# A decoder layer on eight cores: zero-tile warm-up, first projections in three turns, and layer-norm roots by Sqrt

## The diff under test

Six things change. The warm-up matmuls multiply a zero tile that VectorE clears as its first instruction, and no longer wait for the identity; the filler ahead of the first query goes from 9 matmuls to 6. The first query and the first keys run as three turns over the four chunks, hi*hi, hi*lo and lo*hi, each with its own wait. The first weights come as two transfers, the query half first, and ScalarE splits the query half once that half is there. The roots of the first norm come from a Sqrt on ScalarE, a reciprocal and one Newton step on VectorE, with the table of Sqrt loaded at the start and one Exp on a single column after the values of tile 1. The roots' diagonal is made ahead of all four low parts of the value weights. And two chunks of the values of tile 1 stand ahead of the transposes of the other tokens, one between them and the matmul of the roots, and one behind that.

```diff
-FIRST_WAIT = 9
+FIRST_WAIT = 6
-        ln_std, scaled_eps = place("ln_std", [P, QT + 1], F32), place("scaled_eps", [P, 1], F32)
+        ln_std, scaled_eps = place("ln_std", [P, TT + 1], F32), place("scaled_eps", [P, 1], F32)
+        zeros = swap[:, 0:P]
...
-            head_weights(0)
+            sp.dma_start(wqk_raw[:, 0, 0, :], wqk_in[0, :, 0, :]).then_inc(s_first_in, 16)
+            sp.dma_start(wqk_raw[:, 0, 1, :], wqk_in[0, :, 1, :]).then_inc(s_wqk[0], 16)
...
+            def in_three_turns(dst, qk, tokens, x_parts, w_hi_done, w_lo_done):
+                parts = [(wh_hi[:, 0, qk, c * HD:(c + 1) * HD], wh_lo[:, 0, qk, c * HD:(c + 1) * HD],
+                          xT_hi[:, c, tokens], xT_lo[:, c, tokens]) for c in range(KC)]
+                pe.wait_ge(w_hi_done, 1)
+                pe.wait_ge(s_xt_hi, x_parts)
+                for c, (hi, lo, xhi, xlo) in enumerate(parts):
+                    pe.matmul(dst, hi, xhi, start=c == 0, stop=False)
+                pe.wait_ge(s_xt_lo, x_parts)
+                for c, (hi, lo, xhi, xlo) in enumerate(parts):
+                    pe.matmul(dst, hi, xlo, start=False, stop=False)
+                pe.wait_ge(w_lo_done, 1)
+                for c, (hi, lo, xhi, xlo) in enumerate(parts):
+                    last = pe.matmul(dst, lo, xhi, start=False, stop=c == KC - 1)
+                return last
...
-            def keep_clock(count, dst):
+            def keep_clock(count, dst, src=ident[:, :]):
                 for _ in range(count):
-                    pe.matmul(bank[dst][:, 0:P], ident[:, :], ident[:, :], start=True, stop=True)
+                    pe.matmul(bank[dst][:, 0:P], src, src, start=True, stop=True)
+            pe.wait_ge(s_zeros, 1)
+            keep_clock(WARM_UP, SA_BANK, zeros)
             pe.wait_ge(s_const, 2)
-            keep_clock(WARM_UP, SA_BANK)
...
             values(0, 0)
-            values(0, 1, range(1))
+            values(0, 1, range(2))
             transpose_x(2)
             transpose_x(3)
-            values(0, 1, range(1, KC))
+            values(0, 1, range(2, 3))
             rows_of_roots()
+            values(0, 1, range(3, KC))
             first_keys(True)
...
+            load_root_table()
+            deviations(range(QT), 1)
             hi_of_x(0)
             hi_of_x(1)
+            act.wait_ge(s_first_in, 16)
+            copy(wh_hi[:, 0, 0, :], wqk_raw[:, 0, 0, :], s_first_hi)
             act.wait_ge(s_wqk[0], 16)
-            copy(wh_hi[:, 0, 0, :], wqk_raw[:, 0, 0, :], s_first_hi)
             copy(wh_hi[:, 0, 1, :], wqk_raw[:, 0, 1, :], s_wqk_hi)
             for c in range(KC):
                 hi_of_value_weights(0, c)
             copy_values(0, 0)
+            deviations(range(QT, TT), 2)
             hi_of_x(2)
...
             copy_values(0, 1)
+            act.activation(ln_std[:, TT:TT + 1], scaled_eps[:, :], ACT.Exp)
...
+            def roots(tiles, count):
+                negative_variance(tiles, count)
+                guess, square, improve = root_steps(tiles, count)
+                in_turn(guess())
+                in_turn(square())
+                improve().then_inc(s_root, 1)
+            dve.memset(zeros, 0.0).then_inc(s_zeros, 1)
             own, others = range(QT), range(QT, TT)
-            means_of(own)
-            root_seed(own)
-            for factor in NEWTON[:-2]:
-                newton(own, factor)
+            means_of(own, 1)
+            roots(own, 1)
             lo_of_x(0)
             lo_of_x(1)
             lo_of_first_weights(0, s_first_hi, s_first_lo)
             lo_of_first_weights(1, s_wqk_hi, s_wqk_lo)
-            newton(own, NEWTON[-2], s_root)
-            lo_of_value_weights(0)
-            lo_of_value_weights(1)
             roots_on_diagonal(own)
-            lo_of_value_weights(2)
-            lo_of_value_weights(3)
-            means_of(others)
-            norm_root(others, s_root)
+            for c in range(KC):
+                lo_of_value_weights(c)
+            means_of(others, 2)
+            roots(others, 2)
             roots_on_diagonal(others)
```

More of the change, by code:

```diff
@@ L242, in decoder_layer @@
         s_wqk, s_wo, s_wv = [sem("s_wqk0"), sem("s_wqk1")], [sem("s_wo0"), sem("s_wo1")], [sem(f"s_wv{c}") for c in range(KC)]
-        s_const = sem("s_const")
+        s_const, s_zeros = sem("s_const"), sem("s_zeros")
         s_root, s_diag, s_rows, s_rope_t = sem("s_root"), sem("s_diag"), sem("s_rows"), sem("s_rope_t")
@@ L250, in decoder_layer @@
         s_ca = [sem("s_ca_vector"), sem("s_ca_scalar")]
+        s_first_in = sem("s_first_query_in")
         s_first_hi, s_first_lo = sem("s_first_query_hi"), sem("s_first_query_lo")
@@ L478, in values @@
                     last.then_inc(s_v, 1)
-            def first_query():
[L481 to L487, removed]
+            def in_three_turns(dst, qk, tokens, x_parts, w_hi_done, w_lo_done):
[12 more added lines that the diff above has]
+                return last
+            def first_query():
+                in_three_turns(bank[Q_BANK][:, 0:Q], 0, slice(0, Q), QT, s_first_hi, s_first_lo).then_inc(s_proj[0], 1)
             def first_keys(others):
-                pe.wait_ge(s_wqk_lo, 1)
-                pe.wait_ge(s_xt_lo, (QT, TT)[others])
                 tokens = slice(Q, S) if others else slice(0, Q)
[L493 to L496, removed]
+                last = in_three_turns(bank[K_BANK][:, tokens], 1, tokens, (QT, TT)[others], s_wqk_hi, s_wqk_lo)
                 if others:
@@ L847, in cross_exponentials, with deviations, load_root_table @@
                                accum_out=cross_sum[:, t:t + 1]).then_inc(s_cexp, 1)
+            def deviations(tiles, count):
+                n = slice(tiles[0], tiles[-1] + 1)
+                act.wait_ge(s_var, count)
+                act.activation(ln_std[:, n], ln_mv[:, n, 1], ACT.Sqrt, bias=scaled_eps[:, :], scale=ROOT_SCALE).then_inc(s_std, 1)
+            def load_root_table():
+                act.wait_ge(s_const, 4)
+                act.activation(ln_std[:, TT:TT + 1], scaled_eps[:, :], ACT.Sqrt)
+            load_root_table()
+            deviations(range(QT), 1)
             hi_of_x(0)
             hi_of_x(1)
+            act.wait_ge(s_first_in, 16)
+            copy(wh_hi[:, 0, 0, :], wqk_raw[:, 0, 0, :], s_first_hi)
             act.wait_ge(s_wqk[0], 16)
-            copy(wh_hi[:, 0, 0, :], wqk_raw[:, 0, 0, :], s_first_hi)
             copy(wh_hi[:, 0, 1, :], wqk_raw[:, 0, 1, :], s_wqk_hi)
@@ L933, in _ @@
             hi_of_last_context(1)
[L934 to L942, removed]
+            load_root_table()
+            deviations(range(QT), 3)
             copy_turned_x(TT + 1)
@@ L946, in _ @@
                 act.activation(xn[:, t, :], x[:, t, :], ACT.Identity, bias=ln_tmp[:, t:t + 1]).then_inc(s_x1_less, 1)
-            deviations(range(1), 2)
-            deviations(range(1, 2), 3)
+            deviations(range(1), 4)
+            deviations(range(1, 2), 5)
             hi_of_x(TT + QT)
@@ L988, in norm_moments, with negative_variance @@
                 return dve.bn_stats(ln_stats[:, t, half or 0, :], token_tile(t)[:, cols])
[L990 to L997, removed]
+            def negative_variance(tiles, count):
                 n = slice(tiles[0], tiles[-1] + 1)
-                var, root = ln_var[:, n], ln_rstd[:, n]
-                in_turn(dve.tensor_scalar(var, ln_mv[:, n, 1], EPS, None, ALU.add))
-                in_turn(dve.tensor_scalar(root.bitcast(I32), var.bitcast(I32), -0.5, RSQRT_SEED, ALU.mult, ALU.add))
@@ L1004, in newton, with root_steps @@
-            def newton(tiles, factor, done=None):
+                dve.wait_ge(s_var, count)
+                in_turn(dve.tensor_scalar(ln_var[:, n], ln_mv[:, n, 1], EPS, -1.0, ALU.add, ALU.mult))
+            def root_steps(tiles, count):
                 n = slice(tiles[0], tiles[-1] + 1)
[L1006 to L1017, removed]
@@ L1019, in norm_root, with guess, square @@
-            def norm_root(tiles, done=None):
-                root_seed(tiles)
-                for factor in NEWTON[:-2]:
-                    newton(tiles, factor)
-                newton(tiles, NEWTON[-2], done)
+                def guess():
+                    dve.wait_ge(s_std, count)
+                    return dve.reciprocal(ln_rstd[:, n], ln_std[:, n])
+                def square():
+                    for t in tiles:
+                        one = slice(t, t + 1)
+                        last = dve.scalar_tensor_tensor(out=ln_tmp[:, one], in0=ln_rstd[:, one], scalar=ln_var[:, one],
+                                                        in1=ln_rstd[:, one], op0=ALU.mult, op1=ALU.mult)
+                    return last
@@ L1025, in apply_norm, with improve @@
+                def improve():
+                    return dve.scalar_tensor_tensor(out=ln_rstd[:, n], in0=ln_tmp[:, n], scalar=3.0 / ROOT_SCALE,
+                                                    in1=ln_rstd[:, n], op0=ALU.add, op1=ALU.mult)
```

(21 more changed lines are left out.)

## The program it belongs to

```python
def reference(x, ctx, Wq, Wk, Wv, Wo, ...):
    x = x + attn(layernorm(x), Wq, Wk, Wv, Wo)   # 16 heads of 128, rope, causal softmax
    x = x + xattn(layernorm(x), ctx, ...)        # energy = (ctx Wq' + bq)(ctx Wk' + bk)'
    x = x + ffn(layernorm(x), gate, up, down)    # codes times block scales, gelu(gate) * up
    return x
# x: (4, 512, 512), layernorm: (x - mean) / sqrt(var + 1e-5)
```

## Baseline

| | before |
|---|---|
| median of 3 runs | 363.44 us (362.63 to 381.25) |
| the profiled execution, its time | 362.98 us |
| its span on the slowest core | 360.8 us |
| PE busy | 353.1 us (98%) |
| PEld busy | 310.6 us (86%) |
| DVE busy | 313.5 us (87%) |
| ACT busy | 197.7 us (55%) |
| POOL busy | 85.4 us (24%) |
| granted TensorE clock, both dies | 1.000 |

### Profiler output for the unedited kernel

One profiled execution on the slowest core, in us unless ns is written; L12 is line 12 of the kernel. 1 busy time (PEld: TensorE's weight loads), 2 busy tenths in 40 slices (PEclk: granted clock), 3 DMA queues, 4 the chain that ended last, 5 costly groups with the idle time before them and its releaser, 6 DMA issues.

```text
span 360.8 us, 6024 instructions; the slowest of 8 cores (359.3 to 360.8 us)
## 1 busy us (share of the span) xinstructions
PE 353.1 (98%) x2162; PEld 310.6 (86%) x2162; DVE 313.5 (87%) x627; ACT 197.7 (55%) x348; POOL 85.4 (24%) x58
## 2 busy tenths in 40 slices
PE   8999999999999999999999999899999999999996
PEld 8878788888888888887776889799999999999995
DVE  4999999889998878887798588999999999999963
ACT  2457565766557565574785635555544444445530
POOL 0054355532455313440675302000000000000000
PEclk9999999999999999999999999999999999999999
DMA  6997644346334263212101000001000111000001
GB/s 171 296 282 115 194 119 118 80 99 140 109 104 129 76 198 110 89 36 76 51 22 37 3 2 29 31 29 31 29 31 30 38 42 40 29 31 0 2 0 58
DMA packets 13853, 28.04 MB, mean 78 GB/s; under 512 B 1664, under 2 KB 4480, under 8 KB 13824
## 3 DMA queue, kind: packets, MB, share of 16 engines
q1 hardware_dynamic: 13824, 27.66, 27.5%
HBM read 27.13 MB, written 0.52 MB: 77 GB/s over the span
## 4 chain that ended last, share of the span: by engine, by line
PE 86%; DVE 6%; DMA 3%; issue 2%; SPq 1%; ACT 1%; DVEq 0%
PE bank L443 23%; PE bank L444 22%; PE bank L445 22%; PE bank L528 3%; DMA x_others<-x_in 3%; PE bank L575 2%; PE bank L704 2%; PE bank L556 2%; PE bank L557 2%; PE bank L559 2%; DVE w_f L1159 1%; PE bank L591 1%; PE bank L580 1%; PE bank L570 1%; PE bank L571 1%
## 5 line engine op out<-in xcount | busy, mean ns | idle before, releaser
L444 PE MATMUL bank<-xT,w_hi 128*128 128x256 f32 x252 | 70.9, 281 | 0.0
L445 PE MATMUL bank<-xT,w_lo 128*128 128x256 f32 x252 | 70.8, 281 | 0.0
L443 PE MATMUL bank<-xT,w_hi 128*128 128x256 f32 x252 | 70.8, 281 | 0.0
L770 ACT ACTIVATE w_hi<-w_f 128x1024 fp32r<-128x1024 f32 x48 | 50.5, 1056 | 30.0 <-DVE w_f L1159 29.0
L397 POOL TENSOR_TENSOR wh_lo<-wqk_raw,wh_hi 128x1024 fp32r<-128x1024 f32 x15 | 36.0, 2403 | 109.0 <-ACT wh_hi L770 90.7
L1165 DVE TENSOR_TENSOR w_lo<-w_f,w_hi 128x1024 fp32r<-128x1024 f32 x45 | 54.8, 1219 | 0.5 <-ACT w_hi L770 0.5
L443 PEld LDWEIGHTS bank<-xT,w_hi 128*128 128x128 f32 x252 | 47.6, 189 | 0.5
L444 PEld LDWEIGHTS bank<-xT,w_hi 128*128 128x128 f32 x252 | 47.4, 188 | 0.5
L445 PEld LDWEIGHTS bank<-xT,w_lo 128*128 128x128 f32 x252 | 47.7, 189 | 0.0
L443 PE MATMUL bank<-xT,wh_hi 128*128 128x256 f32 (+1 forms) x132 | 44.1, 334 | 0.4 <-DVE wh_lo L1044 0.2
L445 PE MATMUL bank<-xT,wh_lo 128*128 128x256 f32 (+1 forms) x132 | 44.1, 334 | 0.0
(11 more groups left out here) (152 smaller groups left out, 818.3 us busy)
## 6 DMA issues: line engine op xcount, KB each, us to landing
wqk_raw<-wqk_in SPq DMA_DIRECT2D x16, 512.0 KB, 4.3
wv_raw<-wv_in SPq DMA_DIRECT2D x16, 256.0 KB, 6.8
wo_raw<-wo_in SPq DMA_DIRECT2D x16, 256.0 KB, 3.8
scales_gu<-scales_gu_in SPq DMA_DIRECT2D x16, 256.0 KB, 3.5
packed<-codes_in SPq DMA_DIRECT2D x15, 192.0 KB, 5.6
x<-x_in SPq DMA_DIRECT2D x2, 256.0 KB, 3.3
x_others<-x_in SPq DMA_DIRECT2D x2, 256.0 KB, 9.5
rope_t<-rope_in SPq DMA_DIRECT2D x1, 512.0 KB, 11.1
```

What stands on the lines that cost most here:

```text
L443: pe.matmul(dst, hi, rhi, start=first, stop=False)
L444: pe.matmul(dst, hi, rlo, start=False, stop=False)
L445: return pe.matmul(dst, lo, rhi, start=False, stop=last)
L770: act.activation(dst, src, ACT.Copy).then_inc(done, 1)
```

## Expected

The prediction took the other tokens' landing at 15.4 us, then VectorE's work, to bound the opening; TensorE's readiness near 20.3 us left 0.9 us gained: 363.4 - 0.9 = 362.5 us, range 361.5 to 363.6.

## Timing with the edit

Change in run time: -0.22%.

The changed kernel takes 362.18 us (median of 20 runs), the kernel before 362.91 us (median of 20): a ratio of 0.9978, 95% interval 0.9971 to 0.9985. By this ratio it takes 0.80 us less, by the medians 0.73.

The account below looks back on a forecast made before the run.

Parts of the forecast that it names:

- Whatever time the opening gives should arrive at the end whole: Behind the first 21 us of a 361 us span TensorE is nearly always busy, so time gained there reaches the end.
- First query from 10.53 to about 9.3 us: Start of the first query on TensorE, needing only high parts in turns: over 1 us earlier.
- the transposes of the own tokens: In the opening, warm-up on a zero tile starting near 1.0 us would let the transposes go about 0.2 us earlier.
- Roots from 2.14 us to about 1.0: VectorE's roots by reciprocal and one correction: some 1.0 us instead of 2.14, leaving about 1.1 us.
- That lead meets a wall: Other tokens land at 15.4 us and their transposes can't move; from there VectorE sets the opening's end.
- the lead of the first query: The first query's earlier start in the opening, over 1 us, expected to be stopped by the other tokens' landing.
- the counter-case: Split transfer delays other tokens by 0.4 us and table loads start the scores late: about 364.5 us, slower by 0.3%.
- the table loads: Exp and Sqrt table loads, 1.3 us each, fall on ScalarE ahead of the first rotated query, starting the scores late.

## Looking back

### Why the prediction was right in its time and wrong in its account

The forecast was 0.9 us less (362.5 us, from a time before of 363.4 that was the median of three runs; 20 gave 362.9), and 0.80 us less was measured, 362.18 us. Main cause: on every core two chains end within 0.9 us of each other ahead of the first scores, and the change shortens both. One is TensorE's own stream from the first query on; the other runs from the last value weights over ScalarE and VectorE to the other tokens. The roots alone brought 0.5 us (ratio 0.9987), the zero warm-up with the three turns alone 0.6 us (0.9983, with an interval that just touches no difference), and everything together, with the first weights left in one transfer, 1.6 us (0.9956, 1.2 to 2.0 us). The split of that transfer takes 0.8 us back. All of it is decided before the first scores: from there to the end it was 332.46 to 332.79 us on all 64 traced cores.

Point by point:

- "Whatever time the opening gives should arrive at the end whole": right, by those 332.6 us.
- First query from 10.53 to about 9.3 us, over 1 us earlier: right in size. The mean of the 8 cores went from 9.88 to 8.72 us. The forecast put the query at 9.3 although it had the weights' high part at 9.45 by its own reading; nothing came of that, as on the slowest core the two copies started at 8.06 us, where the forecast had taken 8.85. The warm-up started 0.47 us earlier, but the transposes of the own tokens only 0.08 us on the mean (6.36 to 6.28), not 0.2; three fillers fewer alone are 2.17 - 1.50 = 0.67 us of the lead.
- Roots from 2.14 us to about 1.0: right, 0.98 us.
- "That lead meets a wall: the other tokens land at 15.4, and their transposes can't move". This step failed. It was read from one core's chain of waits, and only that core of the eight had VectorE waiting for the tokens. On another core of the kernel before (core 3, timeline) the statistics of the other tokens follow the value weights' low parts without a gap, and those waited for their high part:

```profile
12.52 1.31 ACT L770 ACTIVATE wv_hi<-wv_raw 128x512 fp32r<-128x512 f32 x2 [2.00 <-DMA wv_raw<-wv_in]
13.18 1.37 DVE L1049 TENSOR_TENSOR wv_lo<-wv_raw,wv_hi 128x512 fp32r<-128x512 f32 x2 [0.58 <-ACT wv_hi L770]
14.47 1.28 DVE L988 BATCH_NORM_STATS2 ln_stats<-x_others 128x6 f32<-128x512 f32 x2
...
20.84 0.36 PE L443 MATMUL bank<-xT,wh_hi 128*128 128x256 f32 x1 [0.17 <-DVE xT L1037]
```

  On such cores the wall was the last value weights' landing and the work of ScalarE and VectorE behind it. On three of the eight cores it was no landing at all but TensorE's own stream, 14.35 to 14.38 us from the first value matmul to the first scores without a wait; an earlier query moves all of that stream forward.
- So the prediction gave the lead of the first query nothing and the roots 0.9 us. Alone, the roots brought 0.5 us: the low parts of the other tokens were ready 1.1 us sooner, but TensorE was still busy with three value chunks and the matmul of the roots, so only the wait ahead of the keys went. With the last value weights as the wall, the first scores came 14.73 us behind the start of their high part before the change, 14.32 with the roots alone, 14.33 with warm-up and turns alone, and 13.86 with both and the new order on TensorE.
- What the turns do on the keys of the other tokens was left out: the first turn needs no low parts. With the turns and the old roots, the keys started at 19.84 us, and the low parts were done at 20.42.
- The split transfer stood only in the counter-case, as a delay of 0.4 us. Its cost is real: undoing it made the changed kernel 0.8 us faster by the ratios, 0.6 by the medians, and adding it alone made the kernel before 0.5 us slower (1.0013, 1.0001 to 1.0025). But it was not a delay of all that follows: the last value weights landed at 12.61 us without it and at 12.64 with it (mean of 32 cores each), and it is the slowest core that lost.
- That the sum came out right was luck: the missing loss of the split, 0.8 us, is about as large as the missing gains, the 0.7 us by which the 1.6 us exceed the 0.9 that were forecast.
- The other half of the counter-case, the table loads, did not come. ScalarE loads one table at 0.72 us in both kernels; the one load that is new, in the changed kernel's timeline:

```profile
22.33 1.28 ACT L880 ACT_TABLE_LOAD   x1
23.63 0.20 ACT L880 ACTIVATE ln_std<-scaled_eps 128x1 f32<-128x1 f32 x1
25.18 0.39 ACT L774 ACTIVATE qk_hi<-bank 128x256 fp32r<-128x256 f32 x1 [1.34 <-DVE bank L1068]
```

  The load for Exp lies in a gap, with 1.34 us of idle time left behind it ahead of the first rotated query.

The Trainium skill, in "ScalarE: Activation LUTs", section "What ACT_TABLE_LOAD costs", gives about 1283 ns for the load and 1380 ns of drain beside it. The load's 1.28 us agrees; the drain isn't seen here, as the load starts 0.02 us behind the copy that ends at 22.31 us and the next activation 0.02 us behind the load. With the page's drain in full, as an estimate, load and drain would have ended at 22.33 + 2.66 = 24.99 us, still ahead of 25.18.

The new order on TensorE was not tried alone. Two things are shown. It needs the short roots: with the old ones in the changed kernel, TensorE waited 0.84 us ahead of the matmul of the roots with a value chunk behind it, and the time was 1.0015 of the kernel before. And with the short roots the traces let one read what it does. Core 0 of the kernel with the roots alone, then core 0 of the changed kernel, timelines of PE:

```profile
16.94 1.09 PE L456 MATMUL bank<-ident,xe 128*128 128x128 f32 x8 [0.31 <-DVE xe L1030]
...
27.86 0.28 PE L437 MATMUL bank<-qk_hi 128*128 128x256 f32 x1
```

```profile
17.61 1.04 PE L459 MATMUL bank<-ident,xe 128*128 128x128 f32 x8
...
27.80 0.28 PE L440 MATMUL bank<-qk_hi 128*128 128x256 f32 x1
```

The last value weights' high part starts at 13.53 us on the first and 13.94 on the second. A value chunk more ahead of the transposes fills their wait and puts them 3.67 us behind that start instead of 3.41, and the work from there to the scores is one chunk shorter, 10.19 us instead of 10.92: 0.47 us less in all, the step from 14.32 to 13.86. The low parts are there 0.5 us ahead of the keys on this core (20.26 and 20.78 us), so the turns have nothing to hide on those keys any more.

### What to carry to other kernels

On several cores, read the wait that ends a stage on each of them: the chain of the slowest core named a transfer that held up one core of eight. Where two chains end close together, price each change by what the other chain still allows, and test the parts together as well as alone: here 0.5 and 0.6 us alone stood beside 1.6 us (1.2 to 2.0) for both with a new order on TensorE, an order that brought a wait of 0.84 us as long as the roots were long. A transfer split to serve its first user sooner should be checked by its landing: here the first half landed no sooner alone (7.53 us against 7.57 for the whole), and the kernel lost 0.5 to 0.8 us.

### What the hardware showed that was not expected

- A zero tile warms TensorE up as well as the identity does. The warm-up's matmul records are 0.21 us apart at first in both kernels, and later ones, on every core of both, 0.11 us apart. The pace doubles at a different time on each core: between 4.8 and 7.8 us in the kernel before and between 4.1 and 7.4 us in the changed one. It matters for the opening: the core on which it doubles last has the latest first query, at 10.53 us before and at 9.54 after. The granted clock stands at 1.00 in all these stretches and does not show it. The Trainium skill, "TensorE: Matmul & The Clock Gate", section "What's actually happening", says that the default state is throttled and activity releases it; the pace of the records agrees.
- The landing of the same transfer differs by 2.4 us between the cores of one execution: the last value weights' high part started at 11.57 us on one and at 13.96 on another in the changed kernel. The second is one of the two slowest cores.
- The record of a matmul can begin well inside the one ahead of it, so ends, though the profile models them, can tell more than starts. With the roots alone (core 3) the first key matmul's record starts at 20.51 us, inside the fp32 matmul of the roots, which ends at 21.08, and the next starts only at 21.03; that looks like 0.4 us lost, but their ends follow at 0.11 and 0.12 us (21.19 and 21.31). When the keys do wait, as on core 2 before the change, the bracket says 0.16 us, and the ends lie 0.52 us apart instead of 0.11, which is 0.4 us lost.
